# Block-diagonal keys by two masked passes, and a new order of calls, in a graph-transformer kernel on eight cores

## The chip, the cores and the metric

One Trainium2 chip, all eight NeuronCores, the same program on each with an eighth of the rows. The metric is the time of the slowest core in microseconds: 165.33 us, median of 3 runs (165.22 to 165.91). Smaller is better.

## What is computed

x is (128, 64, 256), adj a 0/1 matrix of 64 x 64 for each of the 128 graphs. First a transformer layer with 8 heads, then two layers of single-head masked attention on the same graphs:

```python
# layer 0, HD = 32
nx = ln(x, ln1_g, ln1_b)
q, k, v = (nx @ w + b for each of wq, wk, wv), split into 8 heads
bias = where(adj > 0, 0.1 * adj * adj, -inf)
attn = softmax(q k^T / sqrt(HD) + bias)
x1 = x + (attn v) @ wo + bo
x2 = x1 + gelu(ln(x1, ln2_g, ln2_b) @ w1 + b1) @ w2 + b2
# layers 1 and 2
for k in range(2):
    q, kk = x @ Wq[k].T + bq[k], x @ Wk[k].T + bk[k]
    attn = softmax(where(adj == 0, -1e10, q kk^T / sqrt(128)))
    x = layer_norm(x + (attn @ x) @ Wc[k].T, ln_g[k], ln_b[k])
```

## The kernel before

A core holds 16 graphs, 1024 rows, as four *chains* of 256 rows (four graphs, two tiles of 128). All weights and activations stay in SBUF; each chain has two PSUM banks, which its jobs take in turn. Products are made of three products of rounded parts (`hi` and `lo`, `hi*hi + lo*hi + hi*lo`), so each operand is split twice: ScalarE writes `hi`, VectorE or GpSimd writes `lo` (value minus `hi`).

The stages of a chain g in layer 0: `a_norm`, `norm_join` (VectorE, statistics), `a_normalise` (GpSimd, `x_hat`), `a_turn` (TensorE, transposes), `a_full`, `a_hi` (ScalarE), `a_lo` (VectorE), `a_qk`, `a_v`, `a_scores` (TensorE; w = 0 is q, 1 is k), then the softmax: `a_add`, `a_max`, `a_shift` (VectorE), `a_exp` (ScalarE), `a_sum`, `a_share` (VectorE), `a_probs` (GpSimd), `a_turn_p` (TensorE), `a_copy_p` (ScalarE); `a_values`, `a_hi_o`, `a_lo_o`, `a_out`, `a_residual`. The MLP: `m_norm`, `m_normalise`, `m_turn`, `m_full`, `m_hi`, `m_lo`, `m_up(g, k)` with k = 0 to 3, `m_gelu`, `h_lo` (VectorE k even, GpSimd k odd), `m_down`, `y_residual`. The last two layers: `l_turn`, `l_hi`, `l_lo`, `l_qk`, `l_xw`, `l_scores`, `l_front`, `l_exps`, `l_turn_p`, `l_copy_p`, `l_mix`, `l_residual`, `l_stats`, `l_centre`, `l_scale`. `m_up(g, 2)` takes the bank of `m_up(g, 0)` and so waits for `m_gelu(g, 0)`, and `m_gelu` and `a_exp` use different tables of ScalarE.

Each engine runs its calls in a list written out by hand, one after another; an instruction waits on semaphores for what it reads or overwrites, and everything behind it on its engine waits with it. Nothing else sets the order. The DMAs are issued by SyncE in one order that the change leaves alone: x of chain 0, the columns, wq and wk, x of chain 1, wv and wo, adj, x of chains 2 and 3, w1, the row vectors; then w2 and the weights of the last two layers, once their buffers are free.

The scores of one graph and four heads are one product: the stationary side is q (128 partitions = 4 heads x 32), the moving side is k laid out block-diagonally, `kT`, so that head j's 64 columns are nonzero on partitions 32j to 32j + 31 alone. kT has two slots, used by chains 0, 2 and 1, 3. Before, its zeros are written once by four memsets (L878 GpSimd, L1060 VectorE) and the blocks by eight pieces of 32 partitions for each chain, four by ScalarE (L661) and four by VectorE (L1125):

```python
for c in range(DC):
    for j in range(QUADS // 2, QUADS):
        at = slice(j * HD, (j + 1) * HD)
        last = ts(kT[at, g % 2, c, :, j, :], keys(src[at, c * ROWS:(c + 1) * ROWS]),
                  col["bk"][at, c:c + 1], None, ALU.add)
```

Lines that the text names: L286 the products, L294 the transposes of activations, L362 scores, L467 `l_mix`, L1089 and L1098 statistics, L1109 `a_lo` and `m_lo`, L1064 and L1068 `lo` of wq, wk and of wv, L1078 to L1085 `edge_terms`, L1138, L1142, L1148, L1152 `a_add`, `a_max`, `a_shift`, `a_sum`, L904 to L916 `a_normalise`, L703 `m_gelu`, L680 `a_exp`.

Of the kernel before, what the change touches and what calls it, by code (L numbers as in the profile page):

```python
# [25 lines left out]
P = 128  # L26
# [29 lines left out]
def gnn_kernel(nc, x, adj, columns, row_vectors, wqkvo, w1, w2, w_net1, out):  # L56
# [17 lines left out]
    with ExitStack() as ctx:  # L74
# [37 lines left out]
        ident = sb("ident", [P, P])  # L112
        minus_half = sb("minus_half", [P, TILES])
# [9 lines left out]
        kT = sb("kT", [P, 2, DC, GRAPHS, QUADS, NODES])  # L123
# [62 lines left out]
        k_half = chain_sems("k_half")  # L186
# [92 lines left out]
        def _(pe):  # L279
# [72 lines left out]
            def a_scores(g, t):  # L352
# [3 lines left out]
                pe.wait_ge(k_half[g], 1)  # L356
# [145 lines left out]
            a_scores(2, 1)  # L502
# [3 lines left out]
            a_out(1)  # L506
            a_turn_p(2, 0)
            m_up(0, 0)
            a_turn_p(3, 0)
            a_turn_p(2, 1)  # L510
            m_up(0, 1)
            m_up(0, 2)
            a_values(2)
            m_turn(1)
            m_up(0, 3)
            a_turn_p(3, 1)
            a_out(2)
            a_values(3)
# [12 lines left out]
            m_turn(3)
            m_down(1, 0)
            m_down(1, 1)
            l_qk(0, 0)
            l_xw(0, 0)
            l_turn(1, 0)
# [11 lines left out]
            l_turn_p(0, 0)
            m_up(3, 2)
            m_up(3, 3)  # L550
            l_mix(0, 0)
            l_mix(1, 0)
            l_qk(2, 0)
# [8 lines left out]
            l_turn(1, 1)  # L562
# [29 lines left out]
        def _(act):  # L592
# [35 lines left out]
            def a_hi(g):  # L628
                norm_hi(g, "a_xT")
# [143 lines left out]
            a_hi(3)
            a_q(2)
            a_exp(0, 1)
            a_k(2)
            a_exp(1, 0)
            a_q(3)
            a_exp(1, 1)
            a_copy_p(0, 0)  # L780
            a_copy_p(0, 1)
            a_k(3)
            a_hi_o(0)
# [22 lines left out]
            a_copy_p(3, 1)
# [650 lines left out]
```

## Time and profile before

| | |
|---|---|
| median of 3 runs | 165.33 us |
| the profiled execution | 165.21 us |
| its span, slowest core (6) | 163.3 us |
| its spans, all cores | 162.1 to 163.3 us |
| PE busy | 143.7 us, 88% of the span |
| ACT busy | 108.3 us, 66% |
| DVE busy | 101.0 us, 62% |
| POOL busy | 87.6 us, 54% |
| DMA | 7.56 MB, first 28 us and one stretch near 60 us |

The profile is one execution. Its times count from a core's first instruction; PE is TensorE, DVE VectorE, ACT ScalarE, POOL GpSimd. A duration includes the filling of the engine's pipeline, so neighbours overlap by some 0.08 us on VectorE; for TensorE's products the distance of two starts is the time that one costs. A busy TensorE may be at the lower of its two clocks, so the granted clock (1.00 is 2.4 GHz, 0.50 is 1.2 GHz) is read beside it.

### The profile page before, as it was taken

What the parts mean: (1) busy time and instruction counts of PE and PEld (TensorE: products, weight loads), DVE (VectorE), ACT (ScalarE), POOL (GpSimd) and SP (SyncE); (2) the same over time, 40 slices, a digit from 0 to 9 for tenths busy, and PEclk for the clock granted to TensorE, in tenths of its full rate; (3) what the DMA queues carried; (4) which work ended last, traced back from release to release, by engine and by line L of the source; (5) the groups of instructions that cost most, each with busy time, mean ns of one, the idle gap of its engine ahead of it and who ended that gap; (6) DMA issues with size and microseconds to landing.
All of it is one profiled execution on the core that took longest, in us unless ns stands there. A gap on an engine that the chain in (4) does not pass through costs nothing.

```text
span 163.3 us, 3309 instructions; the slowest of 8 cores (162.1 to 163.3 us)
## 1 busy us (share of the span) xinstructions
PE 143.7 (88%) x1212; PEld 131.8 (81%) x1212; DVE 101.0 (62%) x256; ACT 108.3 (66%) x251; POOL 87.6 (54%) x124
## 2 busy tenths in 40 slices
PE   6961999999996996999999999999999999999600
PEld 6951998599774895999999999999999899988300
DVE  0249699699999973853264051123657794786694
ACT  3070769997987899976264356999582679877500
POOL 8737049085968695399959904103305320229961
PEclk9997589999999999999999999999999999999985
DMA  4989352000000016000000000000000000000113
GB/s 117 233 230 325 123 178 86 0 4 6 0 0 4 0 16 245 0 0 4 0 0 4 0 0 0 4 2 0 2 4 0 0 4 0 0 0 4 64 64 128
DMA packets 4303, 7.56 MB, mean 46 GB/s; under 512 B 1472, under 2 KB 3520, under 8 KB 3904
## 3 DMA queue, kind: packets, MB, share of 16 engines
q1 hardware_dynamic: 4288, 7.35, 14.6%
q8 instruction: 10, 0.16, 0.4%
q14 instruction: 5, 0.04, 0.1%
HBM read 6.30 MB, written 1.05 MB: 45 GB/s over the span
## 4 chain that ended last, share of the span: by engine, by line
PE 68%; DVE 15%; ACT 7%; POOL 4%; issue 3%; DVEq 0%; POOLq 0%; ACTq 0%
PE bank L286 50%; PE bank L294 4%; PE bank L467 4%; PE bank L312 4%; DVE kT L1125 2%; POOL scratch L916 2%; PE bank L362 2%; PE bank L449 2%; DVE st L1089 2%; DVE scratch L1138 2%; ACT L703 2%; DVE share L1152 2%; DVE res L1234 1%; ACT scratch L636 1%; DVE top L1142 1%
## 5 line engine op out<-in xcount | busy, mean ns | idle before, releaser
L944 POOL TENSOR_TENSOR hT_lo<-scratch,hT_hi 128x512 fp32r<-128x512 f32 x8 | 10.4, 1296 | 24.3 <-ACT hT_hi L709 24.3
L904 POOL TENSOR_SCALAR rstd<-mv 128x2 f32<-128x2 f32 x16 | 4.1, 258 | 31.4 <-DVE mv L1098 31.0
L286 PE MATMUL bank<-xT_hi,w_hi 128*128 128x256 f32 x64 | 18.7, 292 | 1.3 <-ACT scratch L703 1.3
L703 ACT ACTIVATE scratch<-bank,cols 128x256 f32<-128x256 f32 x32 | 13.4, 471 | 8.1 <-DVE hT_lo L1188 4.1
L286 PE MATMUL bank<-w_hi,hT_hi 128*128 128x256 f32 x64 | 18.6, 291 | 0.0
L286 PE MATMUL bank<-w_lo,hT_hi 128*128 128x256 f32 x64 | 18.1, 283 | 0.0
L286 PE MATMUL bank<-xT_lo,w_hi 128*128 128x256 f32 x64 | 18.1, 283 | 0.0
L286 PE MATMUL bank<-w_hi,hT_lo 128*128 128x256 f32 x64 | 18.1, 283 | 0.0
L286 PE MATMUL bank<-xT_hi,w_lo 128*128 128x256 f32 x64 | 18.1, 283 | 0.0
L1089 DVE BATCH_NORM_STATS2 st<-res 128x6 f32<-128x256 f32 x32 | 11.8, 417 | 4.4 <-DMA res<-x 4.1
L286 PEld LDWEIGHTS bank<-xT_hi,w_hi 128*128 128x128 f32 x64 | 12.2, 191 | 1.8 <-issue 1.7
L1104 DVE TENSOR_TENSOR xT_lo<-bank,xT_hi 128x512 fp32r<-128x512 f32 x12 | 8.2, 682 | 8.3 <-ACT xT_hi L716 6.3
L286 PEld LDWEIGHTS bank<-w_hi,hT_hi 128*128 128x128 f32 x64 | 12.2, 191 | 0.2
L286 PEld LDWEIGHTS bank<-w_hi,hT_lo 128*128 128x128 f32 x64 | 12.3, 192 | 0.0
L286 PEld LDWEIGHTS bank<-xT_hi,w_lo 128*128 128x128 f32 x64 | 12.3, 192 | 0.0
L286 PEld LDWEIGHTS bank<-w_lo,hT_hi 128*128 128x128 f32 x64 | 12.3, 192 | 0.0
L286 PEld LDWEIGHTS bank<-xT_lo,w_hi 128*128 128x128 f32 x64 | 12.2, 191 | 0.0
L908 POOL TENSOR_TENSOR rstd<-rstd,minus_half 128x2 f32<-128x2 f32 x16 | 11.7, 730 | 0.5
L742 ACT ACTIVATE le<-scratch,ltop 64x64 f32<-64x64 f32 x32 | 11.1, 346 | 1.2 <-DVE ltop L1209 0.9
L938 POOL TENSOR_TENSOR scratch<-scratch,share 128x512 f32<-128x512 f32 x8 | 9.1, 1140 | 5.1 <-DVE share L1156 5.1
L636 ACT ACTIVATE scratch<-bank,cols 128x256 f32<-128x256 f32 x8 | 4.1, 558 | 11.7 <-PE bank L294 11.5
L920 POOL TENSOR_TENSOR res<-res,rows 128x512 f32<-128x512 f32 x8 | 10.7, 1337 | 0.1
(117 smaller groups left out, 498.7 us busy)
## 6 DMA issues: line engine op xcount, KB each, us to landing
res<-x SPq DMA_DIRECT2D x4, 256.0 KB, 8.6
raw_a<-w_qkvo SPq DMA_DIRECT2D x2, 512.0 KB, 7.1
raw_b<-w SPq DMA_DIRECT2D x1, 1024.0 KB, 13.5
raw_a<-w SPq DMA_DIRECT2D x1, 1024.0 KB, 6.2
raw_b<-w_net SPq DMA_DIRECT2D x1, 1024.0 KB, 5.6
out<-res SPq DMA_DIRECT2D x8, 128.0 KB, 1.8
rows<-row_vectors SPq DMA_DIRECT2D x1, 768.0 KB, 12.0
scratch<-adj SPq DMA_DIRECT2D x1, 256.0 KB, 11.8
```

Source lines behind the costliest of these rows:

```text
L286: last = mm(dst, lhs(t, a), rhs(t, b), start=(n == 0), stop=(n == len(parts) - 1))
L294: last = nc.tensor.transpose(dst[:, c * ROWS + t * P:c * ROWS + (t + 1) * P], src[:, t, c * P:(c + 1) * P], ident[:])
L312: mm(bank[7][:, 0:P], ident[:], ident[:], start=True, stop=True)
L467: last = mm(dst[:, t * D:(t + 1) * D], lpT[g][:, t], lxw[g][:, t], start=True, stop=True)
L703: last = nc.scalar.activation(hf[g][:, k % 2, at], src[:, at], ACT.Gelu, bias=col["b1"][:, f:f + 1])
L742: last = nc.scalar.activation(le[at, g, t, at], ls[g][at, t], ACT.Exp, bias=ltop[at, g, t:t + 1], accum_out=lshare[at, g, t:t + 1])
L908: nc.gpsimd.tensor_tensor(rstd[:, g], rstd[:, g], minus_half[:], ALU.pow).then_inc(rstd_ready[g], 1)
L920: nc.gpsimd.tensor_tensor(res[:, g], res[:, g], row.rearrange("p (t d) -> p t d", t=1) .to_broadcast([P, TILES, D]), ALU.add).then_inc(don ...
L938: nc.gpsimd.tensor_tensor(e, e, spread(share[:, g, t]), ALU.mult).then_inc(p_ready[g], 1)
L944: nc.gpsimd.tensor_tensor(h[1], hf[g][:, k % 2], h[0].bitcast(F32), ALU.subtract)\
L1089: last = nc.vector.bn_stats(st[:, g, t], res[:, g, t])
L1104: tt(dst, src, hi.bitcast(F32), ALU.subtract).then_inc(is_drained(g, job), 1)
```

## The change

`own_quad`, 128 x 4, is 1 where a partition belongs to quad j and 0 elsewhere; five small memsets write it at VectorE's start. `a_k` becomes VectorE's alone: for each of the two halves c, one scalar_tensor_tensor reads the 256 columns of k from PSUM four times over, adds the bias and multiplies by the mask, writing 128 x 1024 elements of kT with the zeros. kT is now laid out by quads first, so the scores product reads its 4 x 64 moving columns with a stride of 256 between quads. ScalarE's half of `a_k` and the memsets of kT are gone. And the lists of calls of all four engines are written in a new order.

```diff
@@ -120,7 +121,7 @@
 
         res = sb("res", [P, CHAINS, TILES, D])
         xT = split("xT", [P, CHAINS, DC, ROWS])
-        kT = sb("kT", [P, 2, DC, GRAPHS, QUADS, NODES])
+        kT = sb("kT", [P, 2, DC, QUADS, GRAPHS * NODES])
         v2 = sb("v2", [P, 2, GRAPHS, H // 2, 2, HD])
         hT = split("hT", [P, 2, FC, ROWS])
         le = sb("le", [P, CHAINS, TILES, P])
@@ -361,7 +361,7 @@
                         n = 2 * t + b
                         last = mm(dst[b * NODES:(b + 1) * NODES, c * 256:(c + 1) * 256],
                                   qT[g][:, c, n * NODES:(n + 1) * NODES],
-                                  kT[:, g % 2, c, n].rearrange("p j k -> p (j k)"), start=True, stop=True)
+                                  kT[:, g % 2, c, :, n * NODES:(n + 1) * NODES], start=True, stop=True)
                 last.then_inc(is_filled(g, job), 1)
 
             def a_turn_p(g, t):
...
@@ -648,23 +648,10 @@
                                                 bias=col["bq"][:, o:o + 1], scale=SCALE0)
                 last.then_inc(is_drained(g, "a_q"), 1)
 
-            def a_k(g):
-
-                src = wait_filled(act, g, "a_k")
-                act.wait_ge(zeroed[g % 2], DC + 1)
-                if g >= 2:
-
-                    wait_filled(act, g - 2, "a_s1")
-                for c in range(DC):
-                    for j in range(QUADS // 2):
-                        at = slice(j * HD, (j + 1) * HD)
-                        last = nc.scalar.activation(kT[at, g % 2, c, :, j, :], keys(src[at, c * ROWS:(c + 1) * ROWS]),
-                                                    ACT.Identity, bias=col["bk"][at, c:c + 1])
-                last.then_inc(k_half[g], 1)
-
             def a_v(g):
 
                 src = wait_filled(act, g, "a_v")[:].rearrange("p (t j a d) -> p t j a d", t=TILES, a=2, d=HD)
+                act.wait_ge(zeroed[g % 2], 1)
                 if g >= 2:
 
...
@@ -1115,15 +1090,15 @@
             def a_k(g):
 
                 src = wait_filled(dve, g, "a_k")
-                dve.wait_ge(zeroed[g % 2], DC + 1)
+                dve.wait_ge(quads, QUADS + 1)
                 if g >= 2:
 
                     wait_filled(dve, g - 2, "a_s1")
+                mask = own_quad[:].rearrange("p (j n) -> p j n", n=1).to_broadcast([P, QUADS, ROWS])
                 for c in range(DC):
-                    for j in range(QUADS // 2, QUADS):
-                        at = slice(j * HD, (j + 1) * HD)
-                        last = ts(kT[at, g % 2, c, :, j, :], keys(src[at, c * ROWS:(c + 1) * ROWS]),
-                                  col["bk"][at, c:c + 1], None, ALU.add)
+                    keys_in = src[:, c * ROWS:(c + 1) * ROWS].rearrange("p (j n) -> p j n", j=1)
+                    last = stt(kT[:, g % 2, c], keys_in.to_broadcast([P, QUADS, ROWS]), col["bk"][:, c:c + 1], mask,
+                               ALU.add, ALU.mult)
                 last.then_inc(is_drained(g, "a_k"), 1)
 
             def a_lo(g):
...
                         .then_inc(l_x[g], 1)
 
 
+            nc.vector.memset(own_quad[:], 0.0).then_inc(quads, 1)
+            dve.wait_ge(quads, 1)
+            for j in range(QUADS):
+                nc.vector.memset(own_quad[j * HD:(j + 1) * HD, j:j + 1], 1.0).then_inc(quads, 1)
             a_norm(0)
             norm_join(0)
```

The lists, where the order matters most. VectorE at the start of the program, before (names as in the code: `st`, `mv` the statistics, `xT_lo` what `a_lo` writes, `w_qkvo_lo` what `split_qk` and `split_v` write):

```order
L1089 BN_STATS st<-res 128x6 x2
L1096 MEMSET spare_d 128x1
L1098 BN_AGGR mv<-st 128x2 x2
L1109 TENSOR_TENSOR xT_lo<-scratch,xT_hi 128x512
L1089 BN_STATS st<-res 128x6 x2
L1096 MEMSET spare_d 128x1
L1098 BN_AGGR mv<-st 128x2 x2
L1060 MEMSET kT 128x1024 x2
L1051 TENSOR_SCALAR cols<-cols 128x2
L1052 TENSOR_SCALAR cols<-cols 128x2
L1064 TENSOR_TENSOR w_qkvo_lo<-raw_a,w_qkvo_hi 128x1024
L1068 TENSOR_TENSOR w_qkvo_lo<-raw_a,w_qkvo_hi 128x512
```

and after, behind the five small memsets:

```order
L1064 BN_STATS st<-res 128x6 x2
L1071 MEMSET spare_d 128x1
L1073 BN_AGGR mv<-st 128x2 x2
L1064 BN_STATS st<-res 128x6 x2
L1071 MEMSET spare_d 128x1
L1073 BN_AGGR mv<-st 128x2 x2
L1029 TENSOR_SCALAR cols<-cols 128x2
L1030 TENSOR_SCALAR cols<-cols 128x2
L1084 TENSOR_TENSOR xT_lo<-scratch,xT_hi 128x512
L1039 TENSOR_TENSOR w_qkvo_lo<-raw_a,w_qkvo_hi 128x1024
L1043 TENSOR_TENSOR w_qkvo_lo<-raw_a,w_qkvo_hi 128x512
L1084 TENSOR_TENSOR xT_lo<-scratch,xT_hi 128x512
```

The statistics of chain 1 now come ahead of `a_lo(0)`, and `a_lo(1)` directly behind the weights.

VectorE just before the end of `m_lo(0)` (`xT_lo<-scratch,xT_hi` in these rows; `scratch<-bank,bias` is `a_add`, `top` `a_max`, `scratch<-scratch,top` `a_shift`, `share<-scratch` `a_sum`), before:

```order
L1138 TENSOR_TENSOR scratch<-bank,bias 128x512
L1142 TENSOR_REDUCE top<-scratch 128x8 x2
L1148 TENSOR_TENSOR scratch<-scratch,top 128x512
L1104 TENSOR_TENSOR xT_lo<-bank,xT_hi 128x2x2x128
L1177 TENSOR_SCALAR scratch<-bank,cols 128x256 x2
L1152 TENSOR_REDUCE share<-scratch 128x8
L1148 TENSOR_TENSOR scratch<-scratch,top 128x512
L1109 TENSOR_TENSOR xT_lo<-scratch,xT_hi 128x512
L1156 RECIPROCAL share<-share 128x8
```

and after:

```order
L1117 TENSOR_REDUCE top<-scratch 128x8 x2
L1079 TENSOR_TENSOR xT_lo<-bank,xT_hi 128x2x2x128
L1123 TENSOR_TENSOR scratch<-scratch,top 128x512 x2
L1152 TENSOR_SCALAR scratch<-bank,cols 128x256 x2
L1127 TENSOR_REDUCE share<-scratch 128x8
L1131 RECIPROCAL share<-share 128x8
L1084 TENSOR_TENSOR xT_lo<-scratch,xT_hi 128x512
L1142 TENSOR_TENSOR res<-bank,res 128x512
L1064 BN_STATS st<-res 128x6 x2
```

`a_add(2, 1)`, `a_max(2, 1)`, `a_shift(2, 1)` and `a_sum(2, 0)` stood ahead of `m_lo(0)`; now they stand behind it, behind `a_residual(1)` and `m_norm(1)`.

ScalarE around the first GELUs (L703, after L690; `scratch<-scratch` of L680, after L667, is `a_exp`), before:

```order
L684 ACTIVATE scratch<-bank 128x512
L703 ACT_TABLE_LOAD
L703 ACTIVATE scratch<-bank,cols 128x256 x2
L709 ACTIVATE hT_hi<-scratch 128x512
L684 ACTIVATE scratch<-bank 128x512 x2
L680 ACT_TABLE_LOAD
L680 ACTIVATE scratch<-scratch 128x512
L703 ACT_TABLE_LOAD
L703 ACTIVATE scratch<-bank,cols 128x256 x2
L709 ACTIVATE hT_hi<-scratch 128x512
L689 ACTIVATE xT_hi<-bank 128x2x2x128
L703 ACTIVATE scratch<-bank,cols 128x256 x2
```

and after:

```order
L690 ACT_TABLE_LOAD
L690 ACTIVATE scratch<-bank,cols 128x256 x2
L696 ACTIVATE hT_hi<-scratch 128x512
L690 ACTIVATE scratch<-bank,cols 128x256 x2
L696 ACTIVATE hT_hi<-scratch 128x512
L671 ACTIVATE scratch<-bank 128x512
L626 ACTIVATE xT_hi<-scratch 128x512
L667 ACT_TABLE_LOAD
L667 ACTIVATE scratch<-scratch 128x512 x2
L690 ACT_TABLE_LOAD
L690 ACTIVATE scratch<-bank,cols 128x256 x2
L696 ACTIVATE hT_hi<-scratch 128x512
```

Both switch from the GELU table to exp and back; before, the two switches surround one `a_exp` behind the first `m_gelu`; after, they surround two, behind the second `m_gelu`. On TensorE, `m_up(0, 0)` now comes ahead of `a_scores(2, 1)` and `a_turn_p(2, 0)`, chain 3 is taken ahead of chain 2 through `a_values`, `a_out` and the MLP's transposes, and `l_mix(1, 0)` stands behind `m_down(3, 1)`. On GpSimd `a_add_bo`, the weights' `lo` quarters and the `m_normalise` calls are interleaved anew.

## Rows read from the trace of the kernel before

**Rows 1.** Cores: span, mean granted TensorE clock.
```profile
core 1: 162.1 us, clock 0.960
...
core 6: 163.3 us, clock 0.962
```
**Rows 2.** One stretch, core 6: length; PE, PEld, DVE, ACT, POOL busy; PEclk, DMA share, GB/s.
```profile
16.50:126.00 109.50, 106.49 (x948) 98.84 (x947) 67.38 (x158) 82.67 (x177) 61.39 (x75) 0.98 0.07 25
```
**Rows 3.** The chain that ended last, core 6: start us, us, what.
```profile
52.96 1.08 PE bank L362 x8
...
127.47 0.87 PE bank L467 x4
```
**Rows 4.** Timeline of the DMA queue's engine, core 1: start us, us.
```profile
2.18 0.43 SPq L256 DMA_DIRECT2D res<-x  x1
```
**Rows 5.** DMA issue of rows 4, core 1: count, KB each, us to landing.
```profile
res<-x SPq DMA_DIRECT2D x1, 256.0 KB, 7.5
```
**Rows 6.** Timeline of VectorE, core 1: start us, us, instruction [idle before <-releaser].
```profile
9.65 0.69 DVE L1109 TENSOR_TENSOR xT_lo<-scratch,xT_hi 128x512 fp32r<-128x512 f32 x1 [5.15 <-ACT xT_hi L626]
10.26 0.74 DVE L1089 BATCH_NORM_STATS2 st<-res 128x6 f32<-128x256 f32 x2
...
13.48 1.22 DVE L1064 TENSOR_TENSOR w_qkvo_lo<-raw_a,w_qkvo_hi 128x1024 fp32r<-128x1024 f32 x1
...
15.43 0.41 DVE L1078 TENSOR_SCALAR scratch<-scratch 128x512 f32<-128x512 int32 x1
15.77 0.68 DVE L1080 SCALAR_TENSOR_TENSOR bias<-scratch 128x512 f32<-128x512 int32 x1
17.95 0.69 DVE L1109 TENSOR_TENSOR xT_lo<-scratch,xT_hi 128x512 fp32r<-128x512 f32 x1 [1.51 <-ACT xT_hi L626]
...
21.69 1.99 DVE L1125 TENSOR_SCALAR kT<-bank,cols 32x256 f32<-32x256 f32 x4
...
23.82 0.25 DVE L1098 BATCH_NORM_AGGREGATE mv<-st 128x2 f32<-128x6 f32 x2
...
54.05 0.67 DVE L1109 TENSOR_TENSOR xT_lo<-scratch,xT_hi 128x512 fp32r<-128x512 f32 x1
```
**Rows 7.** Timeline of GpSimd, core 1.
```profile
11.38 0.22 POOL L904 TENSOR_SCALAR rstd<-mv 128x2 f32<-128x2 f32 x1 [2.47 <-DVE mv L1098]
...
12.84 2.13 POOL L916 TENSOR_SCALAR scratch<-res,neg_mean,rstd 128x256 f32<-128x256 f32 x2
...
23.20 1.10 POOL L916 TENSOR_SCALAR scratch<-res,neg_mean,rstd 128x256 f32<-128x256 f32 x2
```
**Rows 8.** Timeline of TensorE, core 1.
```profile
15.02 1.12 PE L294 MATMUL bank<-ident,scratch 128*128 128x128 f32 x4 [2.78 <-POOL scratch L916]
...
54.82 0.35 PE L286 MATMUL bank<-xT_hi,w_hi 128*128 128x256 f32 x1
```
**Rows 9.** One stretch, core 1, columns as in rows 2.
```profile
21.69:54.72 33.03, 31.44 (x294) 25.54 (x293) 31.25 (x66) 29.57 (x64) 23.45 (x31) 1.00 0.06 26
```
**Rows 10.** Groups by form, core 6: shapes, count, busy us, mean ns, idle before.
```profile
L1125 DVE TENSOR_SCALAR kT<-bank,cols 32x256 f32<-32x256 f32 x16 | 7.8, 487 | 0.3
...
L661 ACT ACTIVATE kT<-bank,cols 32x256 f32<-32x256 f32 x16 | 7.4, 464 | 1.6 <-PE bank L286 1.4
...
L1138 DVE TENSOR_TENSOR scratch<-bank,bias 128x512 f32<-128x512 f32 x8 | 5.4, 676 | 1.3 <-PE bank L362 1.3
...
L1057 DVE TENSOR_TENSOR rows<-rows,bank 128x256 f32<-128x256 f32 x1 | 0.4, 411 | 0.0
```
**Rows 11.** Timeline of TensorE, core 6.
```profile
64.78 0.36 PE L286 MATMUL bank<-xT_hi,w_hi 128*128 128x256 f32 x1 [1.32 <-ACT scratch L703]
```
**Rows 12.** One stretch, core 1, columns as in rows 2.
```profile
12.50:13.00 0.50, 0.00 (x0) 0.00 (x0) 0.47 (x1) 0.00 (x0) 0.42 (x3) 0.54 1.02 410
```
**Rows 13.** Timeline of ScalarE, core 6.
```profile
56.77 1.28 ACT L703 ACT_TABLE_LOAD   x1
58.06 0.84 ACT L703 ACTIVATE scratch<-bank,cols 128x256 f32<-128x256 f32 x2
```

More of the change, by code:

```diff
@@ L501, in _ @@
             a_turn_p(1, 1)
-            a_scores(2, 1)
+            a_scores(3, 0)
             a_values(1)
@@ L506, in _ @@
             a_out(1)
-            a_turn_p(2, 0)
[L508 to L518, printed above, removed]
+            m_up(0, 0)
+            a_scores(2, 1)
+            a_turn_p(3, 0)
+            m_up(0, 1)
+            m_turn(1)
+            m_up(0, 2)
+            m_up(0, 3)
+            a_turn_p(2, 0)
             m_up(1, 0)
             m_up(1, 1)
+            a_turn_p(3, 1)
+            m_up(1, 2)
+            a_values(3)
+            a_turn_p(2, 1)
+            m_up(1, 3)
             a_out(3)
-            m_up(1, 2)
-            m_up(1, 3)
+            a_values(2)
             m_down(0, 0)
+            m_down(0, 1)
+            a_out(2)
+            m_down(1, 0)
+            l_turn(0, 0)
+            m_turn(3)
+            m_down(1, 1)
             m_turn(2)
-            m_down(0, 1)
+            l_qk(0, 0)
+            l_xw(0, 0)
             m_up(2, 0)
             m_up(2, 1)
-            l_turn(0, 0)
+            l_turn(1, 0)
             m_up(2, 2)
[L531 to L536, printed above, removed]
             m_up(2, 3)
+            l_scores(0, 0)
             m_up(3, 0)
+            m_up(3, 1)
+            m_up(3, 2)
+            m_down(2, 0)
+            l_turn_p(0, 0)
+            m_down(2, 1)
+            m_up(3, 3)
+            l_turn(2, 0)
             l_qk(1, 0)
             l_xw(1, 0)
-            l_scores(0, 0)
-            m_down(2, 0)
+            l_mix(0, 0)
             l_scores(1, 0)
-            m_down(2, 1)
-            m_up(3, 1)
-            l_turn(2, 0)
+            m_down(3, 0)
+            l_qk(2, 0)
             l_turn_p(1, 0)
[L548 to L553, printed above, removed]
             l_xw(2, 0)
             l_scores(2, 0)
-            m_down(3, 0)
             m_down(3, 1)
-            l_turn(0, 1)
+            l_mix(1, 0)
             l_turn_p(2, 0)
@@ L753, in _ @@
             a_full(0)
+            split_qk()
             a_hi(0)
-            split_qk()
             split_v()
@@ L768, in _ @@
             a_hi(2)
+            a_full(3)
+            a_hi(3)
             a_exp(0, 0)
+            split_1(0)
             split_1(1)
-            a_full(3)
+            a_exp(0, 1)
+            a_q(3)
+            a_q(2)
+            a_copy_p(0, 0)
             split_1(2)
[L773 to L783, printed above, removed]
             split_1(3)
             split_2(0)
+            a_exp(1, 0)
+            a_copy_p(0, 1)
+            a_hi_o(0)
+            a_exp(1, 1)
             a_v(2)
-            a_exp(2, 0)
+            split_2(1)
+            split_2(2)
+            split_2(3)
             a_copy_p(1, 0)
             a_copy_p(1, 1)
-            split_2(1)
             a_hi_o(1)
@@ L829, in _ @@
             l_exps(0, 0)
+            split_l(3)
+            m_gelu(3, 1)
+            l_hi(1, 0)
+            m_gelu(3, 2)
+            l_copy_p(0, 0)
+            l_hi(2, 0)
+            m_gelu(3, 3)
+            l_copy_qk(1, 0)
             l_copy_xw(1, 0)
             l_exps(1, 0)
[L832 removed]
             l_copy_p(1, 0)
[L834 to L837 removed]
             l_copy_qk(2, 0)
@@ L1292, in _ @@
             a_sum(1, 1)
-            a_max(2, 0)
             a_share(1, 1)
-            a_shift(2, 0)
-            a_add(3, 0)
+            a_add(2, 0)
             a_residual(0)
@@ L1299, in _ @@
             norm_join(0)
+            a_add(3, 0)
+            a_max(2, 0)
+            a_max(3, 0)
+            a_lo_o(1)
+            a_shift(3, 0)
+            a_shift(2, 0)
+            m_full(0)
+            a_sum(3, 0)
+            a_share(3, 0)
+            m_lo(0)
+            a_residual(1)
+            m_norm(1)
+            norm_join(1)
+            a_add(3, 1)
             a_sum(2, 0)
@@ L1302, in _ @@
             a_add(2, 1)
-            a_max(3, 0)
+            a_max(3, 1)
             a_max(2, 1)
-            a_shift(3, 0)
-            a_lo_o(1)
-            m_full(0)
-            a_sum(3, 0)
+            m_full(1)
+            a_shift(3, 1)
+            m_lo(1)
             a_shift(2, 1)
-            m_lo(0)
-            a_share(3, 0)
+            h_lo(0, 0)
+            a_sum(3, 1)
+            a_share(3, 1)
             a_sum(2, 1)
             a_share(2, 1)
-            a_add(3, 1)
-            a_residual(1)
-            m_norm(1)
-            norm_join(1)
-            a_max(3, 1)
-            a_shift(3, 1)
-            a_sum(3, 1)
-            h_lo(0, 0)
-            a_share(3, 1)
+            a_lo_o(3)
+            h_lo(1, 0)
+            h_lo(0, 2)
+            a_residual(3)
+            m_norm(3)
+            norm_join(3)
+            h_lo(1, 2)
             a_lo_o(2)
-            m_full(1)
-            h_lo(0, 2)
-            m_lo(1)
             a_residual(2)
             m_norm(2)
-            a_lo_o(3)
-            h_lo(1, 0)
             norm_join(2)
-            a_residual(3)
+            y_residual(0)
+            l_lo(0, 0)
             m_full(2)
             m_lo(2)
-            h_lo(1, 2)
-            y_residual(0)
-            m_norm(3)
-            norm_join(3)
-            l_lo(0, 0)
             m_full(3)
```

203 lines of the change are left out of this document (91 added, 112 removed).

## The prediction

> **What bounds the kernel now.** The profiled execution took 165.21 us, 0.12 under the median of 165.33; its slowest core spans 163.3, its quickest 162.1 [rows 1], so 1.9 us lie outside the span. First I read the stretches: between 16.5 and 126 us TensorE is busy for 106.49 of 109.5 us, while VectorE has 67.38 and ScalarE 82.67 [rows 2]. The chain of waits, read next, stays there on TensorE's own instructions one behind another, scores and mixes among them [rows 3]. Work taken from another engine pays only where TensorE waits for it: the start, up to about 56 us, and the last layer norms. Third, the timelines by engine of core 1, because a changed head is a matter for the core whose data land last: its `x[1]` is issued at 2.18 and lands 7.5 us later, at 9.7 [rows 4, 5].
>
> The head: VectorE stands idle 5.15 us for `a_lo(0)`, which needs ScalarE, and only then takes the statistics of chain 1 at 10.26 [rows 6]. GpSimd starts on them at 11.38 and has `x_hat` of chain 1 at 14.97 [rows 7]; TensorE turns it at 15.02 after 2.78 idle [rows 8]. 2.93 us behind that turn comes `a_lo(1)` (17.95), and 3.74 behind that the keys, `a_k(0)` (21.69) [rows 6]. From there to the end of `m_lo(0)` (54.05 + 0.67 = 54.72) VectorE is busy 31.25 of 33.03 us [rows 9], and TensorE takes `m_up(0, 0)` up at 54.82, as soon as `m_lo(0)` is done [rows 8]. So until then VectorE is the engine that counts; behind it, TensorE.
>
> **Part 1, the start on core 1.** With `a_norm(1)` ahead of `a_lo(0)`, statistics start at 9.7. The GpSimd start lags them by 11.38 - 10.26 = 1.12, and `x_hat` takes 14.97 - 11.38 = 3.59 [rows 6, 7]: 9.7 + 1.12 + 3.59 = 14.4, 0.6 earlier than before. The 3.59 hold two passes of 2.13 in all, which took 1.10 for chain 2 [rows 7]; in the slow case VectorE was subtracting weights at the same time (`split_qk`, 13.48 [rows 6]), and in the new order it still does. I keep 2.13; the other end is 1.0 us less. By the Trainium skill's GPSIMD Engine Reference, Key points, GpSimd shares its SBUF interfaces with VectorE and contends with its instructions that have two SBUF inputs: by that rule the subtraction, moved forward along with `a_normalise(1)`, goes on hindering it. The trace agrees, 2.13 against 1.10.
>
> `a_lo(1)` follows 2.93 later, at 17.3. Behind it now stand `edge_terms(0)` and `(1)`, which before ran ahead of it while VectorE had to wait anyway: 0.41 + 0.68, about 0.93 with their overlap, and `norm_join(3)`, 0.25 with its small memset about 0.3 [rows 6]. So `a_k(0)` comes 3.74 + 0.93 + 0.3 = 4.97 later, at 22.3: on this core 0.6 *later* than before. The two big memsets of kT (VectorE) and two on GpSimd go away, but in waiting time; five small ones are added, before any x has landed. Both cost nothing, and nothing either without that cover, as the first 4 us are DMA.
>
> **Part 2, the masked pass.** Before: four VectorE pieces of 32x256 at 487 ns and four of ScalarE at 464 ns a chain [rows 10]. Now two passes of 128x1024 with one PSUM operand. Nearest rows: 128x512 from PSUM takes 676 ns, 128x256 from PSUM 411 ns [rows 10], so 256 elements more cost 265 ns, and 1024 cost 676 + 2 x 265 = 1.21 us. Bounds: four times 265 with no fixed part is 1.06; four times an old piece (487 ns, also 256 elements a partition) is 1.95. I take 1.21, as the pass is nearest to the wide rows from PSUM. Two passes 2.42, less four pieces 1.95, is +0.45 a chain, +1.8 for four. ScalarE sheds 16 x 464 ns = 7.4 us; it is not waited for here, so I book nothing.
>
> **Part 3, calls moved behind `m_lo(0)` on VectorE.** `a_add(2, 1)`, `a_max(2, 1)`, `a_shift(2, 1)`, `a_sum(2, 0)`: 4 at some 0.6 (676 less overlap [rows 10]) = -2.4; `norm_join(3)` already counted ahead, -0.3. With part 2: 31.25 - 2.4 - 0.3 + 1.8 = 30.35 busy. The idle 1.78 was mostly waits for score matmuls and for `x_hi`. Walking the new order, scores (0,0) and (0,1) stand in PSUM before `a_add` asks, as two chains of keys and the bias come first, so I leave 0.5 idle; ends 0 and 1.78. `m_lo(0)` ends at 22.3 + 30.35 + 0.5 = 53.15: **-1.6**.
>
> **Part 4, what was moved behind is paid behind.** `m_up(0, 0)` now comes ahead of `a_scores(2, 1)` (about 1.0 [rows 3]) and `a_turn_p(2, 0)` (four transposes, 1.12 at half clock [rows 8], so 0.56 at full): +1.6. Against it `l_mix(1, 0)` (0.87 [rows 3]) moves from ahead of `m_down(3, 1)` into the short wait behind it, where I book it as filling 0.8 that TensorE otherwise spends waiting or at the edges of calls: **+0.8** net. The wait of 1.32 for the first GELUs [rows 11] stays: in the new order `m_up(1, 2)` waits for `m_gelu(1, 0)`, behind two table switches as before. TensorE's order from the first scores of layer 1 on is nearly the same, and so are the final norms: 0. In steady state the score matmuls read kT with a stride between quads; the values product already reads pieces of 64, so 0.
>
> **Sum.** Core 1: -1.6 + 0.8 = -0.8, to 161.3. Core 6, by the same steps, gains more, as its x[1] lands sooner. The slowest core falls from 163.3 to 161.3: -2.0, and 165.21 - 2.0 = **163.2 us**. Own range 161.8 to 164.6 (idle 0 to 1.78, GpSimd not hindered, passes up to 1.4).
>
> **The rivals.**
> A, *the head clears fully* (161.3, chance 0.14). GpSimd unhindered is -1.0, no idle on VectorE -0.5, and 0.4 from fewer waits at the scores. For: VectorE's idle places are few. Also TensorE's clock: on core 1 it falls at about 12.7, with 0.54 granted in that half microsecond [rows 12], half a microsecond behind its last product, and stays at the lower level through the first products. If it stayed at 2.4 GHz, the first 24 would take about half. Against: TensorE is ahead of VectorE there, so it hides. The Trainium skill's TensorE: Matmul & The Clock Gate, What's actually happening, has idle time close the gate and sustained work open it; by it the shorter gap might keep the 2.4 GHz. On core 1 the fall comes before the turn of chain 1 in either order, so that row speaks against it.
>
> B, *the data rule* (165.3, 0.13). If x[1], x[2], x[3] land some 2 us later on the slowest core, the reordering waits for DMA and all of -2.0 goes. For: the head is built on landing times, and new order uses no slack.
>
> C, *the masked pass is dear* (169.0, 0.07): slower. Place: VectorE between 22 and 53 us, saturated. If broadcasting both operands costs as the old pieces did, 1.95 a pass, then 8 x 0.73 = +5.8. It turns to slower from (166.2 - 163.2) / 8 = 0.37 more, a pass of 1.6. For: 32x256 takes 487 against 411 for the plain row. Against: the excess per instruction looks fixed.
>
> D, *table switches* (166.0, 0.06). A load takes 1.28 and the GELU starts 0.01 behind it [rows 13]. In the new order two switches stand between `m_gelu(0, 1)` and `m_gelu(0, 2)`, with TensorE waiting for the GELU after; were each twice as long, +2.8. The Trainium skill's ScalarE: Activation LUTs, What ACT_TABLE_LOAD costs, gives 2.66 for every switch. This case's trace does not agree: 1.28 and no more, so I stay with the row.
>
> **How the numbers follow.** Forecast 0.60, A 0.14, B 0.13, C 0.07, D 0.06. A measurement tells about 0.5%, 0.83 us, from no change: bounds 164.5 and 166.2. Faster: 0.58 of the forecast and A = 0.72. Same: B, most of D and 0.02 of the forecast, less the tail of B, 0.16. Slower: C, the rest of D, and that tail of B, 0.12. The range takes A's low end and B with a little above: 161.0 to 165.6.
>
> **What would show it.** On core 1 `x_hat` of chain 1 near 14.4, the first masked pass near 22.3 (on core 6 near 21), each pass 1.1 to 1.4 us, VectorE without gaps of over half a microsecond up to `m_lo(0)` at 53.2, then TensorE over 97% busy to the last scores. I am wrong if the masked passes exceed 1.6, if `m_up(0, 0)` starts after 54 on core 1, or if TensorE has new gaps of over 1 us between 56 and 126, above all before `m_up(1, 2)`, `m_down(0, 0)` or `m_up(3, 3)`, where the order on ScalarE and GpSimd was rewritten as well.

## The result, and the profile after

The changed kernel takes 166.22 us (median of 8 runs, 166.06 to 166.71) against 165.36 for the kernel before (8 runs): ratio 1.0064, 95% interval 1.005 to 1.0078. It is slower, where 163.2 us and faster had been forecast. The cores (span, granted clock) stand to those of before [rows 1] as

```profile
core 0: 164.2 us, clock 0.963
core 1: 162.2 us, clock 0.967
```

the slowest and the quickest.

The timeline of core 0, now the slowest: first that of VectorE, with the columns of [rows 6]:

```profile
10.13 0.75 DVE L1064 BATCH_NORM_STATS2 st<-res 128x6 f32<-128x256 f32 x2 [5.25 <-DMA res<-x]
...
11.20 0.68 DVE L1084 TENSOR_TENSOR xT_lo<-scratch,xT_hi 128x512 fp32r<-128x512 f32 x1
11.80 1.22 DVE L1039 TENSOR_TENSOR w_qkvo_lo<-raw_a,w_qkvo_hi 128x1024 fp32r<-128x1024 f32 x1
...
18.52 0.69 DVE L1084 TENSOR_TENSOR xT_lo<-scratch,xT_hi 128x512 fp32r<-128x512 f32 x1 [4.89 <-ACT xT_hi L626]
...
37.05 2.09 DVE L1123 TENSOR_TENSOR scratch<-scratch,top 128x512 f32<-128x512 f32 x2
39.06 2.46 DVE L1100 SCALAR_TENSOR_TENSOR kT<-bank,cols,own_quad 128x1024 f32<-128x1024 f32 x2
...
51.28 2.36 DVE L1123 TENSOR_TENSOR scratch<-scratch,top 128x512 f32<-128x512 f32 x2
...
55.30 0.64 DVE L1084 TENSOR_TENSOR xT_lo<-scratch,xT_hi 128x512 fp32r<-128x512 f32 x1
```

and GpSimd's, the normalisation of chain 1 and, at 51.46, the add of the b2 row to chain 0:

```profile
11.26 0.70 POOL L884 TENSOR_SCALAR rstd<-mv 128x2 f32<-128x2 f32 x1 [1.97 <-DVE mv L1073]
12.05 1.05 POOL L886 TENSOR_SCALAR neg_mean<-mv 128x2 f32<-128x2 f32 x1
13.06 1.13 POOL L888 TENSOR_TENSOR rstd<-rstd,minus_half 128x2 f32<-128x2 f32 x1
...
14.45 1.09 POOL L896 TENSOR_SCALAR scratch<-res,neg_mean,rstd 128x256 f32<-128x256 f32 x2
...
51.46 1.63 POOL L900 TENSOR_TENSOR res<-res,rows 128x512 f32<-128x512 f32 x1
```

The statistics of chain 1 wait for the DMA now. `a_lo(1)` (18.52) waits 4.89 us behind the weights. The masked passes are 1.23 us each (2.46 for two). Two pairs of shifts (`a_shift`) take over 2 us, where such a pair takes 1.28 in the kernel before (core 0, at 36.96 us). `m_lo(0)` starts at 55.30. TensorE, core 0, the rows with idle time ahead of them:

```profile
40.91 1.15 PE L386 MATMUL bank<-scratch,v 128*64 128x64 f32 x32 [1.50 <-ACT scratch L671]
45.27 0.36 PE L287 MATMUL bank<-w_qkvo_hi,xT_hi 128*128 128x256 f32 x1 [0.74 <-issue]
51.43 0.66 PE L295 MATMUL bank<-ident,scratch 128*128 128x128 f32 x4 [1.54 <-POOL scratch L896]
56.04 0.36 PE L287 MATMUL bank<-xT_hi,w_hi 128*128 128x256 f32 x1 [1.23 <-issue]
69.40 0.36 PE L287 MATMUL bank<-xT_hi,w_hi 128*128 128x256 f32 x1 [1.38 <-ACT scratch L690]
```

They are `a_values(0)` (waiting for ScalarE's copy of the turned probabilities), `a_out(0)`, `m_turn(0)`, `m_up(0, 0)` (waiting for `m_lo(0)`) and `m_up(1, 2)`. The kernel before had between 28 and 75 us only two of that size, for the GELU [rows 11] and for `m_turn(0)`, here on core 0:

```profile
51.60 0.66 PE L294 MATMUL bank<-ident,scratch 128*128 128x128 f32 x4 [1.40 <-POOL scratch L916]
```

Three numbers sum a kernel up in what follows, each the mean over the eight cores of one trace: the start of `a_k(0)`, the **list** from there to the start of `m_lo(0)`, and what lies **behind** that start to the end of the span. Beside them stands TensorE's idle time in three stretches (from us to us), the length less its busy time, from the view by stretches.

| kernel | a_k(0) | list | behind | span | idle 0:28 | 28:50 | 50:75 |
|---|---|---|---|---|---|---|---|
| before | 22.07 | 32.47 | 108.08 | 162.61 | 6.63 | 0.23 | 2.80 |
| changed | 22.16 | 32.42 | 108.94 | 163.53 | 5.99 | 2.89 | 3.51 |

So the start and the list are where they were, and the loss of 0.9 us is all behind `m_lo(0)`. But TensorE idles 2.7 us more up to 75 us and the span grows by only 0.9: over the whole span TensorE's idle time rose from 19.9 to 22.6 us and its busy time fell from 142.7 to 140.9. Something else had become quicker.

### The profile page after: what moved, and what is told of

Read it like the earlier page. It is cut to its first block, busy times and chain, and to the rows that moved or that the text cites. A ratio compares the mean times of both kernels' runs of the same rounds, so it can differ in the third digit from the quotient of the medians.

```text
span 164.2 us, 3276 instructions; the slowest of 8 cores (162.2 to 164.2 us)
## 1 busy us (share of the span) xinstructions
PE 140.6 (86%) x1212; PEld 128.6 (78%) x1212; DVE 102.4 (62%) x251; ACT 101.5 (62%) x235; POOL 86.0 (52%) x122
## 3 DMA queue, kind: packets, MB, share of 16 engines
HBM read 6.30 MB, written 1.05 MB: 45 GB/s over the span
## 4 chain that ended last, share of the span: by engine, by line
PE 58%; POOL 13%; ACT 11%; DVE 6%; DMA 5%; issue 4%; SPq 1%; DVEq 0%; ACTq 0%
PE bank L287 42%; DMA res<-x 5%; PE bank L467 4%; PE bank L362 4%; PE bank L295 4%; ACT scratch L690 3%; POOL scratch L896 3%; POOL hT_lo L924 3%; ACT hT_hi L696 2%; POOL res L900 2%; POOL rstd L888 2%; DVE st L1064 2%; PE bank L449 2%; ACT scratch L671 2%; POOL w_l_lo L869 2%
## 5 line engine op out<-in xcount | busy, mean ns | idle before, releaser
L690 ACT ACTIVATE scratch<-bank,cols 128x256 f32<-128x256 f32 x32 | 13.4, 470 | 4.6 <-POOL hT_lo L924 2.5
```

What stands on the lines that cost most here:

```text
L690: last = nc.scalar.activation(hf[g][:, k % 2, at], src[:, at], ACT.Gelu, bias=col["b1"][:, f:f + 1])
```

## Experiments

Theory at first: the calls moved behind `m_lo(0)` are paid there, and what they free ahead of it is eaten by VectorE and GpSimd slowing each other. Rivals: the masked pass costs it; or the start. Times are compared by the ratio to runs of the kernel before on the same chip.

### Each part alone

**e1**: the order of the kernel before, with the masked passes (on GpSimd and VectorE the kT memsets go, on ScalarE its `a_k`).

> The order of the kernel before, with the masked passes of the change (the cleared keys and ScalarE's half of the pieces are gone). Theory (the passes cost little, the new order is what spoils the result): two passes of 1.21 us for a chain in place of four pieces, +0.45 us a chain on VectorE, of which some lies in VectorE's idle time: 165.4 to 166.4 us. Rival (the masked pass is what made the kernel slower, on a VectorE that has no time to spare): the whole of four times 0.45 us and more shows, 166.9 us or above.

164.99 us, ratio 0.9984 (0.9972 to 0.9996): below the expected range and slightly faster than before, so the rival falls. VectorE's busy time in the list rose from 30.59 to 31.65 us and the list itself not at all (32.41), as its idle time shrank. `a_k(0)` came 0.3 later. Yet what lies behind `m_lo(0)` took 107.32, not 108.08. That gain no step had foreseen.

The 0.3 us go with GpSimd, whose `x_hat` of chain 1 is ready 0.4 us later on the mean of the cores. With the big memsets of kT gone, VectorE subtracts the weights right beside the normalisation of chain 1, whose first instruction took 0.22 before [rows 7] and in e1, core 1,

```profile
11.42 1.24 POOL L884 TENSOR_SCALAR rstd<-mv 128x2 f32<-128x2 f32 x1 [2.48 <-DVE mv L1073]
```

The whole normalisation took 3.59 to 3.63 us on the eight cores before, and 3.85 to 4.60 in e1.

**e2**: the new order with the eight pieces.

> The order of the change, with the eight pieces for a chain of the kernel before and its cleared keys (ScalarE's half placed behind its own call for q). Theory (the new order gives back ahead of m_lo(0) little more than it costs behind it): 165.2 to 166.4 us, no better than the kernel before by more than 0.2 us. Rival (the mask's cost hides a gain of the order): 164.7 us or below.

173.36 us, ratio 1.048. This says nothing of the mask: I had to choose where ScalarE's `a_k` goes in the new order, and then VectorE waits 2.66 us and TensorE 5.00 for ScalarE, and VectorE 2.45 for TensorE (core 0). It shows only that, placed so, the pieces find no room in the new order.

**e3** and **e7**: the changed kernel, the b2 row's add moved. Both are in one cut here: the first line with a plus is e3's new place, the second e7's.

```diff
             m_normalise(0)
-            m_add_b2(0)
             a_probs(3, 0)
             a_add_bo(2)
+            m_add_b2(0)
             m_normalise(1)
+            m_add_b2(0)
```

> The changed kernel, with GpSimd's call that adds the b2 row to chain 0 (1.63 us, it begins at 51.46 us beside VectorE's a_shift(3,0) and a_shift(2,0)) moved behind probs(3,0) and add_bo(2). Theory (VectorE and GpSimd slow each other where both read two operands of SBUF): the two shifts fall from 2.36 us to about 1.3, m_lo(0) begins about 1 us earlier, and the time is 165.2 us. Rival (the shifts are long for another reason, or probs(3,0), which takes the place of the call, costs as much): the shifts stay above 2 us, or the wait for chain 0's normalised rows still decides, and the time stays at 166.2 us.

> The changed kernel, with GpSimd's call that adds the b2 row to chain 0 moved behind the normalisation of chain 1. In the run with it behind add_bo(2) the shifts were as short as expected and m_lo(0) began 1.3 us earlier, but all of it was given back behind, where TensorE waited 1.34 us for chain 1's normalised rows, ahead of which the call then stood. Theory (the gain was real and lost to that wait): m_lo(0) 1.3 us earlier again, the wait for chain 1's rows under 0.5 us, 165.0 to 165.4 us. Rival (TensorE's work left behind m_lo(0) grows by what comes earlier, since it has less done by then): 166.0 to 166.6 us again.

e3: 166.61 us, ratio 1.0081 (1.0051 to 1.0111); e7: 166.03 us, 1.005 (1.0036 to 1.0064). Of e7, core 0, the shifts that took 2.36, and the add that took 1.63, later:

```profile
51.27 1.28 DVE L1123 TENSOR_TENSOR scratch<-scratch,top 128x512 f32<-128x512 f32 x2
```

```profile
59.60 1.28 POOL L900 TENSOR_TENSOR res<-res,rows 128x512 f32<-128x512 f32 x1
```

So the contention is real, 1.08 us of VectorE and 0.35 of GpSimd (1.63 against 1.28 for the same add later): the rule of the Trainium skill's GPSIMD Engine Reference, Key points, that GpSimd contends with VectorE's instructions of two SBUF inputs, agrees with these rows. `m_lo(0)` began 1.3 (e3) and 1.1 us (e7) earlier. But "behind" grew to 110.02 and 109.76, and the end hardly moved. The theory was right on the mechanism and wrong on what it is worth.

**e4**: the changed kernel with the old start (up to `a_k(0)`, VectorE and ScalarE).

> The changed kernel, with VectorE's and ScalarE's order up to a_k(0) as in the kernel before (a_lo(0) ahead of the statistics of chain 1, edge terms 0 and 1 ahead of a_lo(1)). Theory (the order of the start is worth nothing, since the landing of x[1], GpSimd's normalise under contention and the calls behind a_lo(1) set its end): a_k(0) begins at the same time within 0.4 us on the mean of the cores, and the time is 165.9 to 166.5 us. Rival (the new start costs the slowest core 0.9 us, which the old one gives back): a_k(0) of the mean of the cores 0.5 us earlier or more, 165.4 us.

167.14 us, ratio 1.0117 (1.0097 to 1.0138): worse than expected. `a_k(0)` is 0.5 us later. The new start is a gain.

### Where the unforeseen gain comes from

In e1 TensorE's products were shorter than before. One thing that e1 and the change share and that reaches every product is the new 16-byte tile `own_quad`: in the built program each tile begins at a multiple of 32 bytes, so all tiles named behind it, xT, kT, hT and scratch among them, lie 32 bytes further on, and the split weights do not. **e5** is the kernel before and one tile that nothing uses; **e11** and **e12** have it 96 and 64 bytes long; **e6** is the changed kernel with `own_quad` as the last tile.

```diff
         ident = sb("ident", [P, P])
+        unused = sb("unused", [P, QUADS])
         minus_half = sb("minus_half", [P, TILES])
```

> The kernel before, and nothing else than a tile of 16 bytes that no instruction uses, at the place in the list of tiles where the change puts own_quad; xT, kT, hT and scratch move on by 32 bytes, the weights stay. Theory (the masks' gain on TensorE, products of 283 ns that take 279 to 281, comes from where the tiles lie, not from the masks): TensorE is busy 1.3 to 1.8 us less, the products with xT take 279 ns, and the time is 164.0 to 164.6 us. Rival (it comes from the keys' new layout or from ScalarE's missing pieces): the products stay at 283 ns and the time at 165.3 us.

> The changed kernel, with own_quad as the last tile, so that every other tile lies where it lies in the kernel before. Theory (place of the tiles): the products with xT take 283 ns again, TensorE is busy 1.3 to 1.8 us more, and the time is 167.2 to 168.0 us. Rival (keys' layout, ScalarE's pieces): 279 ns and 166.2 us as the changed kernel.

> The kernel before with 96 unused bytes where the run before had 16 (xT, kT, hT and scratch moved on by 96 bytes instead of 32). Theory (it counts where in a block of 64 bytes a tile begins, 0 or 32): products with xT take 279 ns, 163.9 to 164.3 us. Rival (the distance itself or a larger block counts): products of another duration, and another time.

> The kernel before with 64 unused bytes. Theory (blocks of 64 bytes): products at 283 ns as before, 165.0 to 165.4 us. Rival (a block of 128 bytes, or any move from the old place helps): 279 to 281 ns, 164.0 to 164.6 us.

Groups of TensorE, core 0, 75 to 125 us (count, busy us, mean ns, idle): before,

```profile
L286 PE MATMUL bank<-w_hi,hT_lo 128*128 128x256 f32 x63 | 17.8, 283 | 0.0
L286 PE MATMUL bank<-xT_lo,w_hi 128*128 128x256 f32 x36 | 10.2, 283 | 0.0
```

e5,

```profile
L287 PE MATMUL bank<-w_hi,hT_lo 128*128 128x256 f32 x64 | 18.0, 281 | 0.0
...
L287 PE MATMUL bank<-xT_lo,w_hi 128*128 128x256 f32 x36 | 10.0, 279 | 0.0
```

e12,

```profile
L287 PE MATMUL bank<-w_hi,hT_lo 128*128 128x256 f32 x64 | 17.7, 277 | 0.0
...
L287 PE MATMUL bank<-xT_lo,w_hi 128*128 128x256 f32 x33 | 9.2, 279 | 0.0
```

| moved on by | us | ratio (95%) | behind m_lo(0) |
|---|---|---|---|
| 0 (before) | 165.1 to 165.3 | 1 | 108.08 |
| 32 bytes (e5) | 163.96 | 0.9932 (0.992 to 0.9944) | 107.30 |
| 64 (e12) | 163.29 | 0.9884 (0.9865 to 0.9904) | 106.39 |
| 96 (e11) | 164.82 | 0.9973 (0.9959 to 0.9988) | 107.64 |
| change, 0 (e6) | 167.26 | 1.0128 (1.0111 to 1.0145) | 109.76 |

A tile that nothing uses is worth 1.2 us, and 2 us at 64 bytes. My rule of 64-byte blocks is wrong (64 is the best place, 96 the worst but one); the old place, at which xT, hT and the weights all begin at a multiple of 128 bytes, is the slowest of the four. Without this the change costs 1.3%.

The rows above give durations, which overlap. What a product costs is the distance from its start to the next start, and that moved further. Its mean between 75 and 125 us, cores 0 and 6, for products with hT and with xT: 119.9 and 119.9 ns at the old place (in e6 too), 118.2 and 117.1 at 32 bytes, 113.9 and 116.8 at 64, 118.1 and 119.4 at 96. The order is that of the whole times. TensorE's busy time, mean of the cores, follows: 142.7 us before and in e6, 141.0 in e5, 139.9 in e12.

### TensorE's waits in the middle

**e8**: `a_scores(2, 1)` ahead of `m_up(0, 0)`. **e9**: e7 and e8 together. **e10**: e9, and ScalarE's `a_copy_p(0, 1)` ahead of `a_exp(1, 0)` and `split_2(0)`. **e13**: e9 with keys and scores earlier:

```diff
+            a_k(2)
             a_shift(1, 0)
             a_shift(1, 1)
-            a_k(2)
+            a_k(3)
             a_sum(1, 0)
-            a_k(3)
...
+            a_scores(2, 0)
             a_values(0)
-            a_scores(2, 0)
             a_v(3)
+            a_scores(3, 0)
             a_out(0)
```

(Its old place, behind `a_turn_p(1, 1)`, goes.)

> The changed kernel, with TensorE's scores(2,1) (1.08 us) ahead of m_up(0,0), as in the kernel before, where TensorE waits 1.23 us for m_lo(0). Theory (the order of the change moved work from this wait to behind it): the wait falls to 0.2 us or less and the time by 0.9 to 1.1 us, 165.2 us. Rival (the chains behind are bound by VectorE and not by TensorE's list): the time stays within 0.3 us of 166.2 us, and another wait grows by 1 us.

> The changed kernel with both moves at once: scores(2,1) ahead of m_up(0,0) on TensorE, and the b2 row's add to chain 0 behind the normalisation of chain 1 on GpSimd. Alone, each took one wait of TensorE away (for m_lo(0), for chain 1's rows) and met the other. Theory (two waits in a row, each hidden behind the other): both are under 0.5 us, and the time is 164.8 to 165.4 us. Rival (VectorE's and ScalarE's lists behind bound it as well): TensorE waits later for a gelu or a weight's low half, and the time is 165.8 us or more.

> As the kernel with both moves, and on ScalarE copy_p(0,1) ahead of exp(1,0) and of w2's first piece, where TensorE waited 1.4 us for it at 41 us. Theory (TensorE's idle time in this stretch is work that is left over behind m_lo(0)): the wait falls by 0.6 to 0.8 us, and the time by 0.5 us against the kernel with both moves, 164.3 to 164.9 us. Rival (VectorE's list sets the start of m_lo(0), and the waits just move to m_turn(0)): the same time within 0.2 us.

> The kernel with both moves (scores(2,1) back, the b2 row's add later), and between 28 and 50 us: VectorE's a_k(2) ahead of the shifts of chain 1 and a_k(3) ahead of sum(1,0); TensorE's scores(2,0) ahead of values(0) and scores(3,0) ahead of out(0), as in the kernel before. Theory (TensorE's idle 2.4 us between 28 and 50 us are the loss of the new order): this idle time falls by 1 us or more and the time by 0.6 to 1.2 us against the kernel with both moves, 164.7 to 165.3 us. Rival (VectorE's calls set the pace there whatever TensorE's order): the idle time moves to out(0), m_turn(0) or m_up(0,0), and the time stays at 165.7 us or more.

In this order 166.18 us, 165.81, 165.89 and 166.72; ratios 1.0072, 1.0048 (1.0026 to 1.0071), 1.0062 and 1.008. The rivals hold each time. On core 0: in e8 the wait of 1.23 for `m_lo(0)` goes and one of 1.25 for chain 1's normalised rows appears behind it; in e9 both are gone or 0.46, and 0.63 for GpSimd's low half of a weight appears; in e13 the wait at `a_values(0)` halves and 0.90 appears at `a_values(1)`. Idle time of 28:50 and 50:75 together: 6.4 us in the change, 6.0 in e9, 5.9 in e13. Moving single calls moves waits.

### Start, and ahead of or behind a cut

**e14**: e1 with the new start of VectorE and ScalarE. **e16**: e12 with the same start. **e15**: the changed kernel, 32 unused bytes more.

> The masked passes in the order of the kernel before, and of the new order VectorE's and ScalarE's calls up to a_k(0) alone (statistics of chain 1 ahead of a_lo(0), a_lo(1) ahead of the edge terms). Theory (the new start is a gain of TensorE's time that stands by itself, and the loss is behind it): TensorE idles 0.8 to 1.1 us less in the first 16 us, and the time is 164.0 to 164.6 us. Rival (the start's gain comes back as waits between 28 and 60 us, as VectorE sets the pace there): 164.8 to 165.4 us, and the idle time between 28 and 60 us grows by what the start saves.

> The kernel before with 64 unused bytes (163.3 us) and the new start on VectorE and ScalarE, with the old eight pieces. Theory (as for the masked passes with the new start): 162.3 to 162.9 us. Rival (the start's gain comes back as waits): 163.1 to 163.7 us.

> The changed kernel with 32 unused bytes more, so that xT, kT, hT and scratch lie 64 bytes on from their old places and not 32. Theory (the effect of the places is TensorE's own duration and adds to any order): products with hT take 277 ns in place of 281, and the time is 165.3 to 165.7 us, 0.7 us under the changed kernel. Rival (with TensorE waiting elsewhere, shorter products turn into longer waits): 166.0 us or more.

e14: 164.54 us, 0.9957 (0.9939 to 0.9976); e16: 162.39, 0.9819 (0.9781 to 0.9857); e15: 165.67, 1.0041 (1.0022 to 1.006). The new start and the tiles' places are gains of their own and, within the intervals, add up: e16, with neither masks nor the rest of the new order, is the fastest kernel here, by the ratios about 3.0 us under the kernel before and 4.0 under the change. Its six runs lie between 161.47 and 164.04 us, so the size is less sure than the sign.

**e17** has the changed order up to one cut in all four lists (TensorE: `a_scores(3, 0)`, about 48 us) and what is left in the old order; **e18** is e14 up to that cut and what is left in the new order.

> The changed kernel's order up to the cut (TensorE: scores(3,0); VectorE: a_k(3); ScalarE: exp(1,1); GpSimd: probs(1,1)), and the calls that are left in the order of the kernel before. Theory (the loss lies between 28 and 48 us, where TensorE idles 2.4 us more): 165.8 to 166.4 us. Rival (it lies behind the cut, where chain 3 is taken ahead of chain 2 and scores(2,1) and turn_p(2,0) stand behind m_up(0,0)): 164.4 to 165.0 us.

> The new start with the old order up to the cut, and the calls that are left in the order of the change. Theory (the loss lies ahead of the cut): 164.4 to 165.0 us. Rival (it lies behind the cut): 165.8 to 166.4 us.

e18: 166.42 us, ratio 1.0081 (1.0055 to 1.0107); e17: 171.03, 1.0379. e18 against e14 differs only behind the cut and bears the whole loss. e17 fits neither expectation: the old order behind the new one stalls (3.31 us at `m_turn(0)`), so the two losses do not add up, and it only shows that the halves of the new order belong together. Timeline of TensorE, core 0; e14,

```profile
47.49 1.08 PE L362 MATMUL bank<-kT,scratch 128*64 128x256 f32 x8
48.45 1.15 PE L386 MATMUL bank<-scratch,v 128*64 128x64 f32 x32
50.91 0.66 PE L295 MATMUL bank<-ident,scratch 128*128 128x128 f32 x4 [1.31 <-POOL scratch L896]
```

and e18:

```profile
48.14 1.15 PE L386 MATMUL bank<-scratch,v 128*64 128x64 f32 x32 [1.06 <-ACT scratch L671]
50.71 0.66 PE L295 MATMUL bank<-ident,scratch 128*128 128x128 f32 x4 [1.42 <-POOL scratch L896]
...
55.40 0.36 PE L287 MATMUL bank<-xT_hi,w_hi 128*128 128x256 f32 x1 [1.19 <-issue]
```

In e14 `a_scores(2, 1)` (47.49) covers ScalarE's copy ahead of `a_values(1)`, and `a_turn_p(2, 0)` and others stand ahead of `m_up(0, 0)`. In e18 both are behind `m_up(0, 0)`, and TensorE waits 1.06 us ahead of `a_values(1)` and 1.19 ahead of `m_up(0, 0)` in their place. The stretches of the two, core 0 (length; PE, PEld, DVE, ACT, POOL busy; PEclk, DMA share, GB/s): e14,

```profile
40.00:50.00 10.00, 9.34 (x120) 7.38 (x120) 9.89 (x21) 6.24 (x14) 7.56 (x10) 1.00 0.01 2
50.00:60.00 10.00, 8.74 (x70) 7.78 (x71) 9.10 (x21) 9.38 (x18) 8.38 (x10) 1.00 0.08 14
```

and e18:

```profile
40.00:50.00 10.00, 8.24 (x112) 6.96 (x112) 8.37 (x17) 6.94 (x15) 9.74 (x12) 1.00 0.22 57
50.00:60.00 10.00, 7.96 (x61) 6.43 (x62) 9.82 (x20) 6.91 (x13) 6.52 (x11) 1.00 0.16 51
```

TensorE does 1.9 us less in these 20 us. Over the eight cores its idle time up to 148 us is 12.14 against 10.10 us, and the mean span 163.74 against 161.51.

## Why the prediction was wrong

By the ratios, in steps from one kernel to the next, in this one order of steps (e17 shows that another order would share it out differently): places of the tiles -0.68% (e5), masked passes +0.52% (e1), the new start -0.27% (e14), the new order behind the cut +1.24% (e18), and ahead of it -0.17% (within the intervals); in all +0.64%.

- **The premise, and with it Parts 3 and 4: failed.** The prediction's "until then VectorE is the engine that counts; behind it, TensorE" took what lies behind `m_lo(0)` as fixed but for the calls moved there, so that each microsecond by which `m_lo(0)` comes earlier is one off the end. It is not fixed: in e7 `m_lo(0)` begins 1.1 us earlier than in the change, and what lies behind grows from 108.94 to 109.76. TensorE's whole work is the bound (busy 140.6 of 164.2 us on core 0), also ahead of `m_lo(0)`, where it idled 0.23 us between 28 and 50 before and 2.89 after: what it does not do there it has left over.
- **Part 3, -2.2 us (30.35 busy and 0.5 idle): measured 0.** VectorE's list is 32.42 against 32.47. Its idle time did fall, from 1.88 to 0.97, but its busy time rose from 30.59 to 31.45 where it should have fallen by 0.9. The step between, 1.76, is about what the two long pairs of shifts add: a shift was priced at 0.6, and 2.09 and 2.36 us a pair in place of 1.28 are 1.89 more. Beside the first GpSimd multiplies probabilities (`a_probs`), beside the second it adds the b2 row; in e18, with the old order there, the first takes 1.28 again. The second alone is 1.08 us (e7), and even with it mended the time did not follow.
- **Part 4, +0.8: mis-sized.** "Behind" grew by 0.86, which looks like a hit and is luck, as it holds the tiles' gain of 0.78: against e1 it grew by 1.62, and with the tiles at their old places (e6) by 1.68. The calls were counted at 1.6, and nothing of the 0.8 set against them is seen. That these calls are the 1.6 is not shown, as "behind" is not a fixed sum.
- **Part 1: the direction right, one term mis-sized.** `x_hat` of chain 1 was ready 0.9 us earlier on the mean of the cores, and `a_k(0)` was not (22.16 against 22.07), as more calls stand between, which Part 1 had counted. On core 0 x[1] landed only at 10.13, and GpSimd needed 11.26 to 15.54, 4.28 us where 3.59 was booked; over the cores it was 4.17 to 4.63. (On core 1, for which the forecast was made, x[1] now landed 2 us ahead of the 9.7 booked, and `a_k(0)` began at 21.23.) The term put at nothing was the memsets of kT: with them gone the weights' subtraction falls on the normalisation, on core 0 onto its small instructions (0.70, 1.05, 1.13), and e1 has this with the old order too. Still TensorE idled 0.6 us less ahead of 28 us, and e14 shows that the start by itself is worth 0.45 us.
- **Part 2: the pass right, the difference too large.** A pass takes 1.23 us for a predicted 1.21, but VectorE is busy 1.06 us more in e1 and not 1.8. The prices are durations, and the ends of the wide passes overlap with what follows: in e1, core 0, four passes stand 4.72 us before the next call, and in the kernel before the eight pieces 4.05, so a chain costs 0.34 more and not 0.45. e1 against e5 costs 0.9 us. Rival C fell.
- **The sum.** Of the -2.0 us only -0.8 was worked out on core 1; the other 1.2 was the slowest core drawing level with it. It did not: the spans were 1.2 us apart [rows 1] and are now 2.0 apart (162.2 to 164.2), and `a_k(0)` on core 6 began at 22.13 where 21 had been forecast.
- **Right: the score matmuls from the new layout** (eight take 1.08 us, as before [rows 3]) **and the table switches** (a load takes 1.28 us still, and the wait for the GELU is 1.38 for 1.32). Rival D fell.
- **The other rivals.** A fell with Part 3. Its clock stays open: the granted clock in the first 28 us was 0.88 on every core before, and after too but for 0.94 on core 1, but e1 with the old start has 0.94 on two cores. (On core 1 before, the clock fell just behind 12.5 by the 0.54 of [rows 12], 0.3 us behind the last product, and not at 12.7.) B, at 165.3, came nearest, but not by its cause: x[1] on core 0 landed 0.4 us later than the 9.7 booked, not 2.
- **Left out altogether:** that a new small tile moves all others.

Open stays why the place of a tile matters, and which calls behind the cut cost what; single ones did not tell.

## What to carry to other kernels

When one engine is busy seven eighths of the time, add up its idle time over the whole span, also where another engine seems to lead; an earlier start of a call pays only what that sum loses. A call that "waits anyway" may be what fills a wait: before moving it, name what the engine does in its place. And before an edit is judged by less than 1%, hold the tiles' addresses fixed: a new tile of 16 bytes hid half of what this change costs.

## What the hardware showed unexpectedly

Products on TensorE with a `lo` part took 283 ns with xT, hT and the weights at multiples of 128 bytes, 279 with xT and 281 with hT 32 bytes on, 279 and 277 at 64, 282 and 281 at 96, in windows where the granted clock was 1.00, and from start to start 119.9 ns at the old place and 113.9 at best; the whole kernel followed by 0.3 to 1.2%. GpSimd's small instructions of two columns took 0.70 and 1.05 us while VectorE subtracted `a_lo(0)` and the weights beside them, and 0.22 in the kernel before, where VectorE's memsets of kT stood there [rows 7].
